# A gated, recurrent, feed-forward block on eight cores: the gate weights loaded in halves, and work moved between VectorE, GpSimd and PSUM

**Profiler page.** How to read it: one execution, slowest core, us unless ns; L and a number is a source line. 1 busy time by engine, 2 the same in 40 slices (tenths; PEclk the granted TensorE clock), 3 DMA queues, 4 the chain that set the end, 5 groups by cost and what they waited for, 6 DMA issues and landing times.

```text
span 433.5 us, 5139 instructions; the slowest of 8 cores (423.6 to 433.5 us)
## 1 busy us (share of the span) xinstructions
PE 419.9 (97%) x2006; PEld 355.1 (82%) x2006; DVE 313.8 (72%) x482; ACT 155.4 (36%) x230; POOL 110.8 (26%) x114
## 2 busy tenths in 40 slices
PE   5699999999999999999999999999999999999997
PEld 5587877899999997888888888888888888888886
DVE  4697887666678798947668574778485835987975
ACT  1637745436666413405050423232222424050400
POOL 0791799756808580000000000000000000110000
PEclk9588878867888888899999999999999999999999
DMA  6930502202200002523131222252222222252002
GB/s 163 318 137 21 174 3 97 97 2 97 98 2 0 2 0 98 194 87 108 53 121 41 107 78 97 89 194 97 98 97 97 99 97 98 94 197 98 0 2 97
DMA packets 7755, 39.51 MB, mean 91 GB/s; under 512 B 1074, under 2 KB 1458, under 8 KB 3508
## 3 DMA queue, kind: packets, MB, share of 16 engines
q1 hardware_dynamic: 6340, 29.74, 20.1%
q0 software_dynamic: 1392, 9.44, 6.2%
HBM read 38.14 MB, written 1.05 MB: 90 GB/s over the span
## 4 chain that ended last, share of the span: by engine, by line
PE 85%; DVE 8%; DMA 3%; ACT 2%; issue 1%; SPq 0%; POOL 0%; DVEq 0%
PE psum L166 25%; PE psum L167 25%; PE psum L168 25%; DMA raw<-in_wg 3%; DVE a_lo L1348 2%; PE psum L1639 1%; DVE soma L985 1%; PE psum L1640 1%; PE psum L1641 1%; DVE temporal L985 1%; PE psum L1663 1%; PE psum L1646 1%; PE psum L1647 1%; PE psum L1645 1%; DVE w_lo L989 1%
## 5 line engine op out<-in xcount | busy, mean ns | idle before, releaser
L166 PE MATMUL psum<-a_hi,w_hi 128*128 128x512 f32 (+4 forms) x556 | 208.7, 375 | 1.1 <-DVE a_lo L1348 1.0
L167 PE MATMUL psum<-a_lo,w_hi 128*128 128x512 f32 (+4 forms) x556 | 206.6, 372 | 0.0
L168 PE MATMUL psum<-a_hi,w_lo 128*128 128x512 f32 (+4 forms) x556 | 206.2, 371 | 0.0
L166 PEld LDWEIGHTS psum<-a_hi,w_hi 128*128 128x128 f32 x556 | 111.7, 201 | 18.8 <-DVE a_lo L1348 1.4
L168 PEld LDWEIGHTS psum<-a_hi,w_lo 128*128 128x128 f32 x556 | 111.6, 201 | 16.9
L167 PEld LDWEIGHTS psum<-a_lo,w_hi 128*128 128x128 f32 x556 | 111.7, 201 | 16.6
L737 ACT ACTIVATE a_hi<-psum 128x512 fp32r<-128x512 f32 x48 | 28.3, 597 | 141.0 <-PE psum L168 140.9
L1375 DVE SCALAR_TENSOR_TENSOR a_lo<-psum,a_hi 128x512 fp32r<-128x512 f32 x48 | 32.7, 689 | 59.2 <-ACT a_hi L737 59.1
L504 ACT ACTIVATE w_hi<-raw 128x2048 fp32r<-128x2048 f32 x27 | 51.5, 1909 | 13.9 <-DMA raw<-in_wi,row_at 7.6
L1380 DVE TENSOR_TENSOR w_lo<-raw,w_hi 128x2048 fp32r<-128x2048 f32 x21 | 47.9, 2282 | 0.0
L788 POOL DMA_INDIRECT raw<-in_wi,row_at x4 | 3.9, 971 | 167.2 <-DVE x_prefix L1389 167.2
(11 more groups left out here) (259 smaller groups left out, 460.0 us busy)
## 6 DMA issues: line engine op xcount, KB each, us to landing
raw<-in_swi SPq DMA_DIRECT2D x8, 1024.0 KB, 5.1
raw<-in_swo SPq DMA_DIRECT2D x8, 1024.0 KB, 4.8
raw<-in_g SPq DMA_DIRECT2D x3, 1024.0 KB, 4.9
raw<-in_wg SPq DMA_DIRECT2D x2, 1024.0 KB, 13.4
x<-in_xo SPq DMA_DIRECT2D x1, 1024.0 KB, 8.4
x_prefix<-in_xp SPq DMA_DIRECT2D x1, 1024.0 KB, 14.5
raw<-in_wsoma SPq DMA_DIRECT2D x1, 1024.0 KB, 18.4
raw<-in_wtemp SPq DMA_DIRECT2D x1, 1024.0 KB, 9.5
```

Of the source, the lines that this page charges most:

```text
L166: pe.matmul(out, w_hi, x_hi, start=start, stop=False)
L167: pe.matmul(out, w_hi, x_lo, start=False, stop=False)
L168: return pe.matmul(out, w_lo, x_hi, start=False, stop=stop)
```

**Starting point.**

| | before |
|---|---|
| time, median of 3 runs (lowest to highest) | 434.37 us (433.74 to 434.91) |
| the profiled execution's own time | 435.63 us |
| span of its slowest core (core 1) | 433.5 us |
| spans of the 8 cores | 423.6 to 433.5 us |
| mean granted TensorE clock of core 1 | 0.911 |
| PE busy | 419.9 us (97%) |
| DVE busy | 313.8 us (72%) |
| ACT busy | 155.4 us (36%) |
| POOL busy | 110.8 us (26%) |
| chain that ended last, by engine | PE 85%, DVE 8%, DMA 3%, ACT 2% |

**Reference program.**

```python
# layer 0 (per sequence)
ctx    = causal_ema(x, tau_ctx)                       # h = alpha*h + x, over tokens
wg     = sigmoid(concat(x, ctx) @ Wg.T + bg)
gated  = x * wg
h1     = gelu(x @ Wn1.T + bn1)
mod    = 0.5 + sigmoid(h1 @ Wn2.T + bn2)              # 4 columns
traces = [causal_ema(gated * mod[..., d], tau_d) for d in range(4)]
temporal = sum(traces[d] * blend_w[d] for d in range(4))
gate   = sigmoid(temporal @ Wtemp.T + btemp)
soma   = gelu(x @ Wsoma.T + bsoma)
out    = (soma * gate) @ Wout.T
x      = x + layernorm(out) * gamma + beta
# layer 1
x = x + x @ W1[subject].T + b1[subject]
# layer 2: zX * (difference along features) + zY * (difference along tokens) + zR*x*(1-x)
# layer 3: three MLPs (512 -> 2048 -> 512, relu), one of them picked by label, summed by softmax shares
```

**Patch.**

- The gate weights WGX are loaded in two halves (chunks 0 and 1, then 2 and 3), and the own tokens between them, one load a chunk. ScalarE makes the high halves in the same order. TensorE's warm-up has 16 matmuls where it had 13.
- `ctx_start` lies in PSUM. On VectorE the copies of the extra tokens (`extra_tokens`) come after the own tokens' context and its low halves, and `edge_context` ahead of those low halves. The split of the extra tokens comes later too.
- The neighbour sums of W1 and their biases (`side_weights`, `side_biases`) are GpSimd's, and the low half of the output weights is VectorE's: before, it was the other way about.
- The sigmoid of temp and its product with soma stay in temp's PSUM block; the halves of the mix are made from there. TensorE's waits on the bank follow.
- The product of the state's rows comes ahead of the three chunks of temp's second half, and ScalarE reads it ahead of its table load, the high half of W1 and the addition of beta.

```diff
-WARM_UP = 13
+WARM_UP = 16
+CHUNK_PAIRS = (slice(0, K // 2), slice(K // 2, K))
...
-    gate = trace0
...
-    ctx_start, ctx_edge = sb("ctx_start", [P, K]), sb("ctx_edge", [P, K])
+    ctx_edge = sb("ctx_edge", [P, K])
...
+    ctx_start = psum[:, STATE_BANK, 2 * D:2 * D + K]
...
 # SyncE
-        sp.dma_start(x[:, :, OWN], d["xo"]).then_inc(xo_loaded, 16)
-        sp.dma_start(raw_of(WGX)[:], d["wg"][0]).then_inc(wgx_loaded, 16)
+        for i, c in enumerate(CHUNK_PAIRS):
+            sp.dma_start(raw_of(WGX)[:, c, :], d["wg"][0][:, c, :]).then_inc(wgx_loaded[i], 16)
+            if i == 0:
+                for k in range(K):
+                    sp.dma_start(x[:, k, OWN], d["xo"][:, k, :]).then_inc(xo_loaded[k], 16)
...
 # ScalarE
-        act.wait_ge(xo_loaded, 16)
+        def gate_weights_hi(i):
+            act.wait_ge(wgx_loaded[i], 16)
+            for k in range(K)[CHUNK_PAIRS[i]]:
+                act.activation(w(WGX)[0][:, k, :], raw_of(WGX)[:, k, :], ACT.Copy).then_inc(wgx_hi_done, 1)
+
+        gate_weights_hi(0)
         for k in range(K):
+            act.wait_ge(xo_loaded[k], 16)
             act.activation(xo_hi[:, k, OWN], x[:, k, OWN], ACT.Copy).then_inc(xo_hi_done, 1)
-        act.wait_ge(wgx_loaded, 16)
-        for k in range(K):
-            act.activation(w(WGX)[0][:, k, :], raw_of(WGX)[:, k, :], ACT.Copy).then_inc(wgx_hi_done, 1)
+        gate_weights_hi(1)
...
         for j in range(K):
             soma_part(1, j)
+        act.wait_ge(rows_group, 1)
+        act.activation(u_rows, psum[:, ROW_BANK, :].rearrange("p (j n) -> p j n", j=K), ACT.Copy).then_inc(rows_hi_done, 1)
         load_table(ACT.Sigmoid, 3)
...
-        act.wait_ge(rows_group, 1)
-        act.activation(u_rows, psum[:, ROW_BANK, :].rearrange("p (j n) -> p j n", j=K), ACT.Copy).then_inc(rows_hi_done, 1)
...
-            act.activation(gate[:, j, HALF[h]], temp_block(h, j), ACT.Sigmoid, bias=col("btemp", j)).then_inc(gate_done, 1)
+            at = temp_block(h, j)
+            act.activation(at, at, ACT.Sigmoid, bias=col("btemp", j)).then_inc(gate_done, 1)
...
-            act.activation(mix_hi[:, j, HALF[h]], soma[:, j, HALF[h]], ACT.Copy).then_inc(mix_hi_done, 1)
+            act.activation(mix_hi[:, j, HALF[h]], temp_block(h, j), ACT.Copy).then_inc(mix_hi_done, 1)
...
 # GpSimd
         pool.wait_ge(t_lo_ex, 1)
-        weight_lo(OUT)
+        side_weights()      # the same additions, on GpSimd
+        side_biases()
+        wait_lo(pool, OUT)
         weight_lo_by_chunk(W1)
...
 # VectorE
         for k in range(K):
             prefix_context(k)
-        extra_tokens()
...
-        for k in range(K):
-            context_lo(k)
         dve.wait_ge(co_done, K)
...
         dve.tensor_tensor(ctx_p[:, :, LAST], ctx_start[:, :], ctx_edge[:, :], ALU.add).then_inc(edge_context, 1)
+        for k in range(K):
+            context_lo(k)
+        extra_tokens()
         h1_part(1)
...
-        side_weights()
-        side_biases()
+        dve.wait_ge(w_hi_done, OUT + 1 - SOMA)
+        dve.wait_ge(w_lo_done, TEMP + 1 - SOMA)
+        dve.tensor_tensor(w(OUT)[1][:], raw_of(OUT)[:], f(w(OUT)[0][:]), ALU.subtract).then_inc(w_lo_done, 1)
         rows_lo()
...
-            dve.tensor_tensor(soma[:, j, HALF[h]], gate[:, j, HALF[h]], soma[:, j, HALF[h]], ALU.mult).then_inc(mix_done, 1)
+            at = temp_block(h, j)
+            dve.tensor_tensor(at, at, soma[:, j, HALF[h]], ALU.mult).then_inc(mix_done, 1)
...
-            dve.tensor_tensor(mix_lo[:, j, HALF[h]], soma[:, j, HALF[h]], f(mix_hi[:, j, HALF[h]]), ALU.subtract).then_inc(mix_lo_done, 1)
+            dve.tensor_tensor(mix_lo[:, j, HALF[h]], temp_block(h, j), f(mix_hi[:, j, HALF[h]]), ALU.subtract).then_inc(mix_lo_done, 1)
...
 # TensorE
             if MOD_BANK[n] == STATE_BANK:
-                pe.wait_ge(co_done, K)
+                pe.wait_ge(edge_context, 1)
...
         wait_lo(pe, TEMP)
-        by_chunk(TEMP, 1, t_hi, t_lo, temp_block, range(K), lambda k: pe.wait_ge(t_lo_done, k + 1),
-                 lambda i: pe.wait_ge(soma_done, HALVES_AT[0, i]), temp_group, range(K - 1))
         pe.wait_ge(sums_done, 1)
...
         last.then_inc(rows_group, 1)
+        by_chunk(TEMP, 1, t_hi, t_lo, temp_block, range(K), lambda k: pe.wait_ge(t_lo_done, k + 1),
+                 lambda i: pe.wait_ge(soma_done, HALVES_AT[0, i]), temp_group, range(K - 1))
...
-            pe.wait_ge(gate_done, HALVES_AT[0, j])
+            pe.wait_ge(mix_lo_done, HALVES_AT[0, j])
```

More of the change, by code:

```diff
@@ L279, in program @@
     bg_loaded, tokens_loaded = sem("bg_loaded"), sem("tokens_loaded")
-    wgx_loaded = sem("wgx_loaded")
+    wgx_loaded = [sem(f"wgx_loaded{i}") for i in range(len(CHUNK_PAIRS))]
     wgx_hi_done, wgx_lo_done = sem("wgx_hi_done"), sem("wgx_lo_done")
@@ L285, in program @@
     xo_ex_hi, xo_ex_lo, mods_read = sem("xo_ex_hi"), sem("xo_ex_lo"), sem("mods_read")
+    side_biased = sem("side_biased")
     sums_done, rows_group = sem("sums_done"), sem("rows_group")
@@ L292, in program @@
     xp_loaded = sem("xp_loaded")
-    xo_loaded = sem("xo_loaded")
+    xo_loaded = [sem(f"xo_loaded{k}") for k in range(K)]
     raw_loaded = [sem(f"raw_loaded{n}") for n in range(RAW_SLOTS)]
@@ L561, in _ @@
         h1_part(1)
-        act.wait_ge(extras_x, 1)
-        act.activation(xo_hi[:, :, 0:EX], x[:, :, 0:EX], ACT.Copy).then_inc(xo_ex_hi, 1)
         load_table(ACT.Sigmoid, 1)
@@ L580, in _ @@
         sigmoid_wg(2)
+        act.wait_ge(extras_x, 1)
+        act.activation(xo_hi[:, :, 0:EX], x[:, :, 0:EX], ACT.Copy).then_inc(xo_ex_hi, 1)
         weight_hi(SOMA)
@@ L881, in _, with side_weights, side_biases @@
                 .then_inc(b1_loaded, 16)
+        def side_weights():
+            pool.wait_ge(residual_added, K)
+            pool.wait_ge(mods_read, D)
+            left, right = side_raw[:, :, 0:P], side_raw[:, :, P:2 * P]
+            src = raw_of(W1)
+            pool.tensor_tensor(left[:, :, 1:P], src[:, :, P + 1:2 * P], src[:, :, 3 * P:4 * P - 1], ALU.add)
+            pool.tensor_tensor(right[:, :, 0:P - 1], src[:, :, 2 * P:3 * P - 1], src[:, :, 1:P], ALU.add)
+            pool.tensor_tensor(left[:, :, 0:1], src[:, :, P:P + 1], src[:, :, P:P + 1], ALU.add)
+            pool.tensor_tensor(right[:, :, P - 1:P], src[:, :, 3 * P - 1:3 * P], src[:, :, 3 * P - 1:3 * P], ALU.add)\
+               .then_inc(side_summed, 1)
+        def side_biases():
+            inner, outer = b1[:, 1:K - 1], b1_beside[:].rearrange("p s k -> p (s k)")[:, K - 1:K + 1]
+            edges = identity[:, 0:P:P - 1]
+            pool.wait_ge(b1_loaded, 16 * (1 + SIDES))
+            pool_chain(pool.tensor_tensor(side_bias[:, :], inner, outer, ALU.subtract))
+            pool_settled()
+            pool_chain(pool.tensor_tensor(side_bias[:, :], side_bias[:, :], edges, ALU.mult))
+            pool_settled()
+            pool_chain(pool.tensor_tensor(side_bias[:, :], side_bias[:, :], outer, ALU.add))
+            pool_settled()
+            pool_chain(pool.tensor_tensor(side_bias[:, :], side_bias[:, :], inner, ALU.add))
+            pool_settled()
+            pool.tensor_tensor(side_bias[:, :], side_bias[:, :], col("zx").to_broadcast([P, SIDES]), ALU.mult).then_inc(side_biased, 1)
         pool.wait_ge(t_lo_ex, 1)
-        weight_lo(OUT)
+        side_weights()
+        side_biases()
+        wait_lo(pool, OUT)
         weight_lo_by_chunk(W1)
@@ L1040, in _ @@
         for k in range(K):
-            dve.wait_ge(xo_loaded, 16)
+            dve.wait_ge(xo_loaded[k], 16)
             if k == K - 1:
@@ L1058, in _ @@
         dve.tensor_tensor(ctx_p[:, :, LAST], ctx_start[:, :], ctx_edge[:, :], ALU.add).then_inc(edge_context, 1)
+        for k in range(K):
+            context_lo(k)
+        extra_tokens()
         h1_part(1)
-        dve.wait_ge(xo_ex_hi, 1)
-        dve.tensor_tensor(xo_lo[:, :, 0:EX], x[:, :, 0:EX], f(xo_hi[:, :, 0:EX]), ALU.subtract).then_inc(xo_ex_lo, 1)
         def prefix_modulation():
@@ L1197, in _ @@
                 prefix_modulation()
+                dve.wait_ge(xo_ex_hi, 1)
+                dve.tensor_tensor(xo_lo[:, :, 0:EX], x[:, :, 0:EX], f(xo_hi[:, :, 0:EX]), ALU.subtract).then_inc(xo_ex_lo, 1)
             if k == 1:
@@ L1323, in add_features @@
                 dve.wait_ge(side_group, SIDES * (p + 1))
+                dve.wait_ge(side_biased, 1)
                 for n, k in enumerate(CHUNKS_OF[OUTER]):
@@ L1750, in first_mean @@
         def first_mean():
-            pe.wait_ge(gate_done, HALVES_AT[1, 2])
+            pe.wait_ge(mix_lo_done, HALVES_AT[1, 2])
             pe.wait_ge(squares_added, 1)
@@ L1762, in _ @@
         for j in range(K):
-            pe.wait_ge(gate_done, HALVES_AT[0, j])
+            pe.wait_ge(mix_lo_done, HALVES_AT[0, j])
             product(block_of(OUT_BANK, 0, j), OUT, parts(mix_hi, mix_lo, HALF[0]), j,
                     (lambda k: pe.wait_ge(mix_lo_done, HALVES_AT[0, k])) if j == 0 else None).then_inc(out_group, 1)
```

(4 more changed lines are left out.)

**Forecast.** The prediction took TensorE, busy 97% of the span, as the bound, with a win only at the start through VectorE's chain: 434.4 - 4.9 + 0.4 for small new waits = 429.9 us, range 427.5 to 432.6 us.

**After the run.** The kernel now needs 4.1% less time.

The changed kernel took 416.27 us (median of 4 runs, 415.51 to 418.13), the kernel before 434.06 us (4 runs, 433.41 to 434.91): a ratio of 0.959, with a 95% interval of 0.9548 to 0.9633, so 17.8 us less.

A forecast was written before the change was run, and what follows sets the result against it.

The forecast's parts named there:

- The start, forecast as 4.9 us: VectorE's chain to h1's low half: scans start 0.6 us sooner, extra tokens leave the chain for 4.25 us, together 4.9 us.
- The prefix was forecast to land at the same time: At the start: prefix lands at 18.32 us, same bytes ahead; VectorE starts its scans there instead of at 18.94, 0.6 us.
- the start of the own context, forecast as unchanged: ctx_start, listed in VectorE's chain between extra tokens and own scans; no saving was counted for it.
- TensorE's first product, forecast about 4.5 us sooner: At the start: first product begins about 4.5 us sooner, but TensorE's earlier data is not the binding term.
- The change can win only at the start: Whole kernel: TensorE hardly waits after its first 40 us, so elsewhere the change only gives slack or takes it.
- TensorE had no wait there, so I count nothing: In the mix: faster operations mostly pay for ScalarE's later first gate; TensorE had no wait, so nothing was counted.
- With one input in PSUM they should stay near 0.42 us: Mix operations: 1.51 us beside busy GpSimd with both inputs in SBUF, near 0.42 us with one in PSUM.
- ScalarE coming about 1.5 us later to the first gate: In the mix: ScalarE reads the state's rows earlier and so reaches the first gate about 1.5 us later.
- The clock, named as the way to a slower kernel: Denser start holds 0.81 instead of 1.0 some 35 us more: 6.6 us lost, about 436.5 us; slower has chance 0.05.

The follow-up runs named there:

- the start part alone: Kernel before with only half-wise loads, 16 warm-up matmuls, ctx_start in PSUM, extra tokens and their halves later, edge_context earlier: 423.43 us against 428.36, ratio 0.988.

**Why the prediction was wrong.**

The main cause: the change removes two TensorE waits, and the prediction counted only the first. At full clock it takes about 5 us off the start, and further on it removes a TensorE wait of up to 6.9 us for the low half of the rows (the carried state's part in temp). In a comparison at full clock on both sides the change is worth 10.2 us (417.37 against 427.57 us). The other 7.6 of the 17.8 us first measured lie between the two comparisons: the kernel before took 6.5 us more in the first one (434.06 us), where its profile shows 0.81 granted on six cores, and the changed kernel 1.1 us less (416.27 us).

**The start, forecast as 4.9 us: right in size, in part by luck.** With the start part alone the kernel took 423.43 us against 428.36, which is 4.9 us. The chain was the one named: scans of the prefix, extra tokens, start of the own context, own scans, low half of h1. Two of its terms were off and nearly cancelled. The prefix was forecast to land at the same time and the scans to begin 0.6 us sooner; on core 1 they began 0.9 us later, at 19.83 us, when the prefix had landed. And the start of the own context, forecast as unchanged, took 0.23 us where it had taken 1.33 with source and result in SBUF beside GpSimd. Own scans began at 24.70 us instead of 29.10, 4.4 us sooner. TensorE's first product, forecast about 4.5 us sooner, began 3.6 us sooner on core 1 (10.77 against 14.36 us).

**"The change can win only at the start", and of the rest "TensorE had no wait there, so I count nothing": the step that failed.** It put the second part of the change at 0. With the second part alone (side weights to GpSimd, output weights' low half to VectorE, mix in PSUM, rows product first) the kernel took 421.08 us against 428.36, 7.3 us less. The sentence was true of core 1, whose page was read, but not of the cores at full clock: cores 6 and 7 of the very same profile, at 0.979 and 0.975, showed TensorE waiting 6.9 and 6.8 us for the rows' low half. Core 1 had 0.81 granted through this stretch. Its products were so long that VectorE itself waited 5.43 us for the rows, and GpSimd had stopped for 3.76 us, so that VectorE's side work took 6.8 us where core 6 needed 13.0. The waits of core 6 or 7 would have shown it.

**What that wait was made of.** VectorE did the side weights and biases ahead of the rows' low half, with both its inputs in SBUF while GpSimd was computing low halves. On core 6 of the kernel before, an addition of 508 columns in four chunks took 5.12 us and five operations on two columns took 1.2 us each. The addition took 5.08 us on core 1 as well; what differs is the small operations, 1.2 us against 0.16. With the side work given back to VectorE in the changed kernel, the wait was back at 6.9 us and the time was 424.29 us, against 428.36 for the kernel before of that comparison. In that run the wait went with the number of slow small operations: 6.9 us on the cores with six, 2.3 with three, 1.1 with two, none with none. The Trainium skill, page "SBUF — State Buffer", section "SBUF: two separate sides", says that VectorE with two SBUF inputs and a GpSimd operation take a shared port pair in turn, for whole instructions; the traces agree, with 1.51 us against 0.42 for the same multiplication in the kernel before.

**"With one input in PSUM they should stay near 0.42 us": right, and worth something.** They took 0.40 to 0.44 us. Putting the mix back into SBUF brought back operations of 1.5 us, a TensorE wait of 2.1 us, and 3.4 us of time (420.76 against 417.37 us). This is a gain only beside the exchange of the side work: in the kernel before, six of eight cores at full clock ran the mix in 0.42 to 0.43 us in SBUF too, since GpSimd had finished by then; in the changed kernel GpSimd's low halves come later and lie beside the mix (96.69 to 106.76 us on core 7). The prediction let the mix's gain be eaten up by ScalarE coming about 1.5 us later to the first gate. That delay did not come: counted from the end of the carry product, ScalarE reached the first gate after 22.3 to 22.5 us on the six cores of the kernel before that had waited at full clock, after 17.0 and 18.2 us on the two that had hardly waited, and after 16.4 to 18.7 us on the changed kernel's eight cores. VectorE did wait for ScalarE there, 7.24 us on core 7, but TensorE had no wait at that place.

**The parts do not add up to the digit.** 4.9 and 7.3 make 12.2 us, measured are 10.2. The intervals of the two parts (3.9 to 6.6 and 6.1 to 8.7 us, from the ratios) and of the whole (9.1 to 11.9 us) allow both, and the slowest core is not the same one in each. Inside the second part it is the other way about: giving the side work back to VectorE left the changed kernel at 424.29 us, about 7 us above its 417.37 in another comparison, and the mix in SBUF cost 3.4 us, together more than the 7.3 us of the part. So the two pieces need each other. The early rows product was not measured by itself.

**The clock, named as the way to a slower kernel.** The changed kernel did not lose clock by its denser start: 0.983 or more on every core in the first comparison. It was the kernel before whose profile there had the low clock. Six of its cores held about 0.81 until 180 us, and the slowest of them ended 8.2 us after core 7 of the same execution (433.5 and 425.3 us), without that core's 6.8 us wait. In later comparisons the kernel before took 428.36 and 427.57 us. On another chip both kernels had low stretches and took 435.29 and 427.46 us, so the changed kernel is not immune. What is open is why, in the first comparison, the kernel before took 433 to 435 us in all four runs (three of them are those of the time before) and the changed kernel kept its clock. Clocks of the kernel before are known there only of the one profiled execution. No later pair repeated it, and nothing here shows a link to the code. The Trainium skill, page "TensorE: Matmul & The Clock Gate", section "Seeing it yourself", describes a peak-current limiter that takes a whole die to 13/16 of the clock. The 0.81 in the rows is that fraction. The rest differs here: cores 6 and 7 had 1.00 from 120 to 180 us while cores 4 and 5 of their die had 0.81, and seven of the eleven profiles, with all eight cores computing, show 0.97 or more on every core.

**What to carry to other kernels.**

Read the clock before the waits. A core with a low granted clock hides waits for data under its longer products, and the page shows the slowest core, which can be just that one. So price a change on a core at full clock too. Where VectorE and GpSimd work side by side, look for VectorE's small two-input operations in SBUF ahead of something that TensorE needs; move them to GpSimd, or put one operand in PSUM. And when work moves, look at what then falls beside GpSimd's work, as the mix did here.

**What the runs showed of the hardware that was not expected.**

- Idling cost twice. On core 6 of the kernel before, after TensorE's 6.9 us wait, products of 260 columns began every 0.22 us until 108.6 us and every 0.12 us from then on, as before the wait; the granted clock was 0.60 over 104 to 110 us and 1.00 over 110 to 120 us, so it had fallen to the 1.2 GHz level and come back. By these rows the 16 products at the low level cost about 1.5 us (an estimate) beyond the wait:

```profile
105.55 0.42 PE L167 MATMUL psum<-a_lo,w_hi 128*128 128x260 f32 x1
...
109.03 0.28 PE L167 MATMUL psum<-a_lo,w_hi 128*128 128x260 f32 x1
```

- Tiny operations pay the full price of a busy neighbour: an operation on two columns took 0.16 us while GpSimd stood idle (core 1 of the kernel before) and 1.2 us beside it (core 6).
- A low clock and a data wait stood in for each other: in one execution of the kernel before, cores with 1.00, 0.89 and 0.79 granted over 78 to 94 us later waited 6.7 to 6.9, 5.4, and at most 0.7 us for the same data.
- The moment at which a 1 MB load lands differs by core as much as by the order of the loads. With four more loads ahead of it in the issue queue (the same bytes), the prefix's load was issued at 7.06 us instead of 3.81, and on core 1 ScalarE could start on it 1.5 us later. But over the eight cores that start lay within 16.4 to 18.3 us before and 15.7 to 20.3 us after, with medians of 16.9 and 17.3 us, so the delay on core 1 is not shown to be that of the four loads.
